# A recommendation tower on one core: ten instead of eight tables by one-hot products, pairs in three chunks, programs written out

## The chip, the core and the metric

One core of a Trainium2 chip runs the whole kernel. The metric is the device time of one execution in microseconds (us); before the change the median of three runs is 423.43 us.

## What is computed

For 2048 samples, 26 embedding rows of 128 numbers are looked up, one from each table. All inner products between the 26 rows, and between each row and the dense features, form the features of a three-layer perceptron. Cut to what matters:

```python
e = jnp.stack([tbl_0[ids[:, 0]], ..., tbl_25[ids[:, 25]]], axis=1)     # 2048 x 26 x 128
sd = jnp.einsum('bfd,bd->bf', e, dense)                               # rows with dense
ss = jnp.einsum('bfd,bgd->bfg', e, e)                                 # rows with rows
z = jnp.concatenate([dense, sd, ss[:, iu, ju]], axis=1)               # 128 + 26 + 325
h = jnp.concatenate([z, dense], axis=1)                               # 607 features
h = jnp.maximum(h @ W_top1 + b_top1, 0.0)                             # 512
h = jnp.maximum(h @ W_top2 + b_top2, 0.0)                             # 256
y = h @ W_top3                                                        # 1
```

Everything is float32. Tables have 1000, 1250, 12500 or 125000 rows.

## The kernel before

The 2048 samples are 16 tiles of 128, 8 pairs of tiles, 4 sets of four tiles.

**Gathered tables.** 18 of the 26 tables are read by GpSimd (POOL): one indirect DMA (line 230) fetches 128 rows of one table for one tile, so 18 for each tile and 288 in all. They land with a sample on each partition; TensorE transposes them in groups of four (`transpose_rows`, line 280), and DVE and ACT copy the groups from PSUM into `embed` (lines 652 and 454).

**One-hot tables.** The eight tables of 1000 rows stay in SBUF, split into a high and a low part (lines 427 and 613). For each set, DVE compares the ids of a table with the row numbers in eight steps (line 639), each giving a 125x512 one-hot matrix in a ring of four, and TensorE multiplies it with the high and the low part (`look_up`, lines 263 and 265). ACT copies the result to `fixed` (line 432) and, tile by tile, to `embed` (`place_fixed`, line 467). A set's look-ups are all done in one piece, in the middle of the set before.

**Pairs.** `gram_half` (line 299) makes the 27x27 products of each sample of half a tile, four samples side by side in the four quarters of the array's columns. ACT and DVE copy them to `slots` (`copy_slots`, `lay_over`) and then to `zpairs` (`move_slots`, lines 491 and 672), where a pair of tiles stands as four chunks of 128 or 96 rows. `first_layer` (lines 310 and 334), `second_layer` (348) and `third_layer` (364) work on 256 samples.

**Order.** Each engine has a program written out by hand. The first and the last set are written out; the two in the middle are one loop body (`Fori`) on each engine. SP loads the tables, then the weights; ACT loads the ids of later sets, half of them in one transfer of 1 MB (line 442).

Of the kernel before, what the change touches and what calls it, by code (L numbers as in the profile page):

```python
# [1 line left out]

# [4 lines left out]
ALU = mybir.AluOpType  # L7
# [8 lines left out]
NF = F + 1  # L16
# [9 lines left out]
OH_ROWS = 1000  # L26
OH_CHUNKS = 8
OH_K = OH_ROWS // OH_CHUNKS
N_IDS = NO // 2
N_STAGED = 4  # L30

ORDER = GATHERED + ONE_HOT + (F,)

HALF = NF // 2
NSLOT = HALF + 1  # L40
LABEL = [(-s) % NF for s in range(NSLOT)] + [(HALF - s) % NF for s in range(NSLOT - 1)]
QUAD = 32
SPQ = 4
KCH = SPQ


def slot_source(row, slot):

    for over, position in ((False, slot), (True, NSLOT + slot)):
        if position < NF and 1 <= (LABEL[position] - LABEL[row]) % NF <= HALF:  # L50
            return position, over
    return None, False
# [10 lines left out]
def build(nc, gather_ids, one_hot_ids, x_t, tables, w1_pairs, w_top1, b1_cols, w_top2, b2_cols, w3_cols,  # L63
          row_numbers, over_mask, identity, out):
    with ExitStack() as ctx:  # L65
# [6 lines left out]

        index_all = sb("index_all", [128, NT, NG], I32)
        index_now = sb("index_now", [128, 4, NG], I32)
        gathered = sb("gathered", [128, 4, NG, D], F32)
        fixed = sb("fixed", [128, NO, SET], F32)
        dense_t = sb("dense_t", [128, B], F32)
        high = [sb(f"high{k}", [OH_K, OH_CHUNKS, D], F32R) for k in range(NO)]
        low = [sb(f"low{k}", [OH_K, OH_CHUNKS, D], F32R) for k in range(NO)]
        ids_row = sb("ids_row", [128, N_IDS, SET], I32)  # L80
        onehot = [sb(f"onehot{i}", [OH_K, SET], F32R) for i in range(4)]
        embed = [sb(f"embed{i}", [128, TILE, NF], F32) for i in range(2)]
# [6 lines left out]
        row_no = sb("row_no", [128, OH_CHUNKS], F32)  # L89
        mask = sb("mask", [128, NSLOT - 1], I32)  # L90
        ident = sb("ident", [128, 128], F32)

        with ExitStack() as preparation:
            table = [sb(f"table{i}", [OH_K, OH_CHUNKS, D], F32, preparation) for i in range(N_STAGED)]
            w1d_last = sb("w1d_last", [128, H1], F32, preparation)


        slots = sb("slots", [128, NSLOT, 64], F32)
# [3 lines left out]

# [3 lines left out]
        acc = ctx.enter_context(nc.psum_tensor("acc", [128, 4, 512], F32))  # L109

        index_loaded = sem("index_loaded")
        row_numbers_loaded = sem("row_numbers_loaded")
        consts_loaded = sem("consts_loaded")
        weights_loaded = sem("weights_loaded")
        dense_loaded = sem("dense_loaded")
        first_ids_loaded = [sem(f"first_ids_loaded{i}") for i in range(N_IDS)]
        ids_loaded = sem("ids_loaded")  # L120
# [26 lines left out]

        block = ctx.enter_context(nc.Block())

        GROUPS = [range(g, min(g + 4, NG)) for g in range(0, NG, 4)]
        NGR = len(GROUPS)
# [641 lines left out]
```

## Time and profile before

| what | value |
|---|---|
| median of three runs | 423.43 us (423.21 to 423.59) |
| the profiled execution | 421.01 us, span 419.2 us |
| PE busy | 339.9 us (81%), 5472 matmuls |
| weight loads (PEld) busy | 272.3 us (65%) |
| DVE busy | 188.7 us (45%) |
| ACT busy | 144.8 us (35%) |
| POOL busy | 294.9 us (70%), 308 instructions |
| mean granted TensorE clock | 0.934 of full speed |

The profiled execution has its own time, 421.01 us, of which the span from the first to the last instruction is 419.2 us. A busy share is an average over stages with different limits, so each stage is looked at by itself. Matmuls are pipelined: a matmul's own duration is longer than its distance to the next one, and it is the distance that adds up.

### The profile page before, as it was taken

To read this page: it belongs to the slowest core of one execution; us is meant where nothing else is said; L and a number is where in the kernel's file an instruction comes from. 1 tells how busy PE (TensorE), PEld (TensorE's weight loads), DVE (VectorE), ACT (ScalarE), POOL (GpSimd) and SP (SyncE) were. 2 spreads that over 40 slices of the span, in tenths; PEclk is the share of its full clock that TensorE was granted. 3 is DMA by queue.
4 is the path that set the end of the run, shared out by engine and by line. 5 is a ranking of instruction groups with operands and counts; after the bars stand their busy time and mean duration, and the time that the engine had idled before them with its cause. 6 is when DMAs were issued, how large, how long until landed. Compare 5 with 4: busy or idle time off the path is not lost.

```text
span 419.2 us, 12733 instructions
## 1 busy us (share of the span) xinstructions
PE 339.9 (81%) x5472; PEld 272.3 (65%) x5472; DVE 188.7 (45%) x443; ACT 144.8 (35%) x282; POOL 294.9 (70%) x308
## 2 busy tenths in 40 slices
PE   0476658479999978979999849889999887789697
PEld 0354436367887857768878638668878666568575
DVE  2388445129992122379951131269862241131220
ACT  1122123437212155274221442245312364173241
POOL 5788777777777777777777777778777777775000
PEclk9999886969999989999999958969999989899989
DMA  5547883723312227224222244224222222221000
GB/s 128 161 162 214 209 218 117 149 59 95 104 47 56 56 56 151 58 69 106 69 53 58 53 104 108 52 53 123 74 52 53 59 54 53 56 53 45 5 0 1
DMA packets 19191, 35.56 MB, mean 85 GB/s; under 512 B 7897, under 2 KB 8537, under 8 KB 19009
## 3 DMA queue, kind: packets, MB, share of 16 engines
q0 software_dynamic: 9216, 18.89, 17.5%
q10 hardware_dynamic: 3888, 7.34, 7.5%
q1 hardware_dynamic: 6034, 8.53, 7.2%
q8 instruction: 45, 0.74, 0.7%
q14 instruction: 8, 0.07, 0.0%
HBM read 34.73 MB, written 0.01 MB: 83 GB/s over the span
## 4 chain that ended last, share of the span: by engine, by line
POOL 69%; issue 21%; PE 6%; DMA 1%; POOLq 1%; DVE 0%; ACT 0%; ACTq 0%
POOL gathered L230 69%; PE acc L348 2%; PE acc L334 2%; PE gram L299 1%; POOL index_now L213 1%; DMA index_all<-in_gather_ids 1%; PE turned L280 1%; DMA gathered<-in_tbl,index_now 1%; PE acc L310 0%; POOLq L65 0%; DVE h L688 0%; PE acc L364 0%; ACT dense_t L515 0%; POOLq L226 0%; POOLq L213 0%
## 5 line engine op out<-in xcount | busy, mean ns | idle before, releaser
L230 POOL DMA_INDIRECT gathered<-in_tbl,index_now x288 | 291.1, 1011 | 85.6 <-issue 85.6
L263 PE MATMUL acc<-onehot,high 125*128 125x512 f32 x256 | 108.4, 424 | 34.4 <-DVE onehot L639 18.5
L639 DVE TENSOR_SCALAR onehot<-ids_row,row_no 125x512 fp32r<-125x512 int32 x256 | 112.1, 490 | 10.4 <-DMA ids_row<-in_one_hot_ids 5.7
L265 PE MATMUL acc<-onehot,low 125*128 125x512 f32 x256 | 104.6, 409 | 0.0
L299 PE MATMUL gram<-embed 128*27 128x27 f32 x4096 | 64.5, 199 | 27.2 <-issue 22.4
L263 PEld LDWEIGHTS acc<-onehot,high 125*128 125x128 f32 x256 | 51.2, 200 | 48.4 <-issue 35.3
L299 PEld LDWEIGHTS gram<-embed 128*27 128x27 f32 x4096 | 50.3, 110 | 49.1 <-issue 44.6
L334 PE MATMUL acc<-zpairs,w1p 128*128 128x256 f32 (+1 forms) x256 | 60.3, 384 | 2.6 <-issue 1.3
L280 PE MATMUL turned<-ident,gathered 128*128 128x128 f32 x288 | 53.0, 307 | 10.9 <-ACT embed L454 6.5
L265 PEld LDWEIGHTS acc<-onehot,low 125*128 125x128 f32 x256 | 51.4, 201 | 9.6
L334 PEld LDWEIGHTS acc<-zpairs,w1p 128*128 128x128 f32 (+1 forms) x256 | 49.1, 193 | 10.4 <-issue 1.7
L652 DVE COPY embed<-turned 128x512 f32<-128x512 f32 (+1 forms) x40 | 26.0, 649 | 48.7 <-PE turned L280 48.5
L280 PEld LDWEIGHTS turned<-ident,gathered 128*128 128x128 f32 x288 | 34.9, 152 | 17.2 <-ACT embed L454 7.0
L454 ACT COPY embed<-turned 128x512 f32<-128x512 f32 (+1 forms) x40 | 25.0, 626 | 51.8 <-PE turned L280 51.7
L432 ACT COPY fixed<-acc 128x512 f32<-128x512 f32 x32 | 18.7, 586 | 52.0 <-PE acc L265 51.9
L681 DVE TENSOR_SCALAR h<-acc,b 128x256 f32<-128x256 f32 x16 | 7.7, 484 | 63.8 <-PE acc L334 63.8
L660 DVE COPY slots<-gram 128x16 f32<-128x16 f32 x32 | 5.6, 175 | 62.9 <-ACT slots L480 55.4
L467 ACT COPY embed<-fixed 128x1024 f32<-128x1024 f32 (+2 forms) x17 | 32.0, 1879 | 0.0
L491 ACT COPY zpairs<-slots 32x256 f32<-32x256 f32 x80 | 30.1, 377 | 3.5 <-DVE slots L661 2.7
L348 PE MATMUL acc<-h,w 128*128 128x256 f32 x128 | 30.8, 397 | 0.0
L348 PEld LDWEIGHTS acc<-h,w 128*128 128x128 f32 x128 | 25.3, 199 | 3.8
L427 ACT CAST high<-table 125x1024 fp32r<-125x1024 f32 x8 | 8.4, 1046 | 49.5 <-DMA table<-in_tbl 49.5
(21 smaller groups left out, 120.7 us busy)
## 6 DMA issues: line engine op xcount, KB each, us to landing
gathered<-in_tbl,index_now POOLq DMA_INDIRECT x288
ids_row<-in_one_hot_ids ACTq DMA_DIRECT2D x16, 256.0 KB, 3.4
table<-in_tbl SPq DMA_DIRECT2D x8, 500.0 KB
ids_row<-in_one_hot_ids ACTq DMA_DIRECT2D x3, 1024.0 KB, 8.9
ids_row<-in_one_hot_ids SPq DMA_DIRECT2D x4, 256.0 KB, 13.2
dense_t<-in_x_t SPq DMA_DIRECT2D x1, 1024.0 KB, 28.7
w1p<-in_w_pairs SPq DMA_DIRECT2D x1, 1024.0 KB, 15.2
w<-in_w_top SPq DMA_DIRECT2D x1, 512.0 KB, 14.1
```

The lines of the kernel that those rows point to most:

```text
L230: nc.gpsimd.indirect_dma_start(gathered[:, m, g, :], None, tables[f], bass.IndirectOffsetOnAxis(ap=index_now[:, m, g:g + 1], axis=0),).the ...
L263: nc.tensor.matmul(acc[:, k % 2, :], high[k][:, c, :], onehot[c % 4][:], start=(c == 0), stop=False)
L265: nc.tensor.matmul(acc[:, k % 2, :], low[k][:, c, :], onehot[c % 4][:], start=False, stop=(c == USED)).then_inc(onehot_used if c < USED el ...
L280: mm = nc.tensor.transpose(turned[parity][:, n, :], gathered[:, m, r, :], ident[:])
L299: mm = nc.tensor.matmul(gram[b][QUAD * j:QUAD * j + NF, NF * i:NF * (i + 1)], rows, rows, start=True, stop=True)
L334: mm = nc.tensor.matmul(acc[:, c % 2, 0:PAIR], w1p[0:k, s, cols], zpairs[a][0:k, s, :], start=False, stop=(s == KCH - 1))
L348: mm = nc.tensor.matmul(acc[:, 2 + o, 0:PAIR], w2[:, c, 128 * o:128 * (o + 1)], h1[:, c, :], start=(c == 0), stop=(c == 3))
L454: nc.scalar.copy(embed[m % 2][:, :, group[0]:group[-1] + 1], turned[0][:, 0:len(group), :].rearrange("p f n -> p n f")).then_inc(turned_ke ...
L467: ins = nc.scalar.copy(embed[m % 2][:, :, r:end], fixed[:, r - NG:end - NG, TILE * m:TILE * (m + 1)].rearrange("p f n -> p n f"))
L491: ins = nc.scalar.copy(zpairs[a][QUAD * q:QUAD * (q + 1), 0:n, 64 * j:64 * (j + 1)], slots[QUAD * j:QUAD * (j + 1), SPQ * q:SPQ * q + n, :])
L639: nc.vector.tensor_scalar(onehot[c % 4][:], ids_row[0:OH_K, k % N_IDS, :], row_no[0:OH_K, c:c + 1], None, ALU.is_equal).then_inc(onehot_re ...
L652: nc.vector.tensor_copy(embed[m % 2][:, :, group[0]:group[-1] + 1], turned[1][:, 0:len(group), :].rearrange("p f n -> p n f")).then_inc(tu ...
```

## The change

- Tables 0 and 4 (1250 rows, ten steps each) join the one-hot tables: 10 tables with 84 steps for a set instead of 8 with 64, and 16 gathers for a tile instead of 18, in four full groups. Gathered groups stand in a ring of ten (2.5 tiles) instead of four tiles.
- `embed` has 32 rows for a sample: the 27, a second copy of the dense row, and copies of the first four. A sample's product is 32x27, and the 351 pairs are placed in 12 slots of 32 rows, so three chunks of 128 rows instead of four.
- All loops are written out. Look-ups 0 and 1 of the next set stand ahead of a pair's first layer; look-ups 2 to 9 stand between the halves of the Gram products of tiles 2 and 3 of a set, and the transposes between look-up steps or between parts of the layers.
- The last pair of tiles goes through the layers as two halves of 128 samples.
- ids are loaded by SP, one table at a time, and the weights after the tables.

The diff, cut to its core:

```diff
-ONE_HOT = (2, 12, 17, 18, 19, 20, 24, 25)
+ONE_HOT = (2, 12, 17, 18, 19, 20, 24, 25, 0, 4)
+CHUNKS = (8,) * 8 + (10,) * 2
...
+RING = 4
+N_STAGED = 3
+N_ROWS = 10
+N_IDS = 3
...
+ORDER = GATHERED + ONE_HOT + (F, F) + GATHERED[0:4]
+NF = len(ORDER)
...
             for k in range(NO):
+                load_ids(k)
+                load_table(k)
...
+                if k == 6:
+                    sp.dma_start(dense_t[:], x_t).then_inc(dense_loaded, 16)
...
+            for group in range(4 * NT):
+                if group >= N_ROWS:
+                    before = group - N_ROWS
+                    pool.wait_ge(turned_ready[before % 2], before // 2 + 1)
+                for n in range(4):
+                    g = 4 * (group % 4) + n
                     nc.gpsimd.indirect_dma_start(
...
-                        mm = nc.tensor.matmul(gram[b][QUAD * j:QUAD * j + NF, NF * i:NF * (i + 1)],
-                                              rows, rows, start=True, stop=True)
+                        mm = nc.tensor.matmul(gram[b][QUAD * j:QUAD * (j + 1), NC * i:NC * (i + 1)],
+                                              sample, sample[:, 0:NC], start=True, stop=True)
...
-            with pe.Fori(1, NB - 1) as t:
-                four_tiles(t)
-            four_tiles(NB - 1, last=True)
...
+            for t in range(NB):
+                if t > 0:
+                    first_layer(2 * t - 1, looked_up=NO * (t + 1), turning=4 * t)
+                gram_half(4 * t, 0)
+                if t > 0:
+                    second_layer(2 * t - 1, turning=4 * t + 1)
+                else:
+                    for g in range(4):
+                        turn(1, g)
+                gram_half(4 * t, 1)
+                if t > 0:
+                    third_layer(2 * t - 1)
+                gram_half(4 * t + 1, 0)
+                gram_half(4 * t + 1, 1)
+                if t == NB - 1:
+                    break
+                look_up(t + 1, 0)
+                look_up(t + 1, 1)
...
+                first_layer(2 * t, looked_up=NO * (t + 1) + 2)
+                pe.wait_ge(act_out, 8 * t + 2)
+                for g in range(4):
+                    look_up(t + 1, 2, chunks=range(2 * g, 2 * g + 2))
+                    turn(4 * t + 2, g)
+                gram_half(4 * t + 2, 0)
+                pe.wait_ge(dve_out, 6 * t + 2)
+                look_up(t + 1, 3)
+                gram_half(4 * t + 2, 1)
+                second_layer(2 * t)
+                look_up(t + 1, 4)
+                third_layer(2 * t)
+                look_up(t + 1, 5)
+                for g in range(4):
+                    look_up(t + 1, 6, chunks=range(2 * g, 2 * g + 2))
+                    turn(4 * t + 3, g)
+                gram_half(4 * t + 3, 0)
+                look_up(t + 1, 7)
+                gram_half(4 * t + 3, 1)
+                look_up(t + 1, 8)
+                look_up(t + 1, 9)
+            v = 2 * (NB - 1)
+            first_layer(v, turning=NT - 2)
+            gram_half(NT - 2, 0)
+            second_layer(v)
+            gram_half(NT - 2, 1)
+            third_layer(v)
+            first_layer(v + 1)
+            second_layer(v + 1)
+            for g in range(4):
+                turn(NT - 1, g)
+            gram_half(NT - 1, 0)
+            gram_half(NT - 1, 1)
+            third_layer(v + 1)
+            first_layer(v + 2)
+            second_layer(v + 2)
+            third_layer(v + 2)
```

On PE, before, the last look-ups of a set are followed by the Gram products of tile 2, which stand without look-ups between their halves (`gram` is the product of one sample, x63 of 64 for half a tile; the names in brackets are the semaphores waited for):

```order
L263 MATMUL acc<-onehot,high 128x512 [waits onehot_ready]
L265 MATMUL acc<-onehot,low 128x512
L299 MATMUL gram<-embed 27x27 [waits turned_kept1,slots_ready,turned_kept0,fixed_placed]
L299 MATMUL gram<-embed 27x27 x63
L299 MATMUL gram<-embed 27x27 [waits slots_ready]
L299 MATMUL gram<-embed 27x27 x7
L280 MATMUL turned<-ident,gathered 128x128 [waits turned_kept1,rows_landed3]
```

On PE in the changed kernel, at tile 3 of the first set, the tile's last transposes (`turned`) stand right ahead of its Gram products, and a look-up follows them:

```order
L290 MATMUL found<-onehot,low 128x512
L299 MATMUL turned<-ident,gathered 128x128 [waits turned_kept1,rows_landed5]
L299 MATMUL turned<-ident,gathered 128x128 x3
L312 MATMUL gram<-embed 32x27 [waits turned_kept1,slots_ready,turned_kept0,fixed_placed]
L312 MATMUL gram<-embed 32x27 x63
L288 MATMUL found<-onehot,high 128x512 [waits onehot_ready,lookup_kept]
L290 MATMUL found<-onehot,low 128x512
```

So a look-up now stands behind half a tile's products, and the transposes moved from inside the second half to ahead of the first. On SP, before, the tables are followed by everything else; the last of them and what comes then:

```order
L188 DMA table<-in_tbl 125x1024 [waits low_ready] x4
L190 DMA ident<-in_identity 128x128
L191 DMA mask<-in_over_mask 128x13
L192 DMA dense_t<-in_x_t 128x2048
L193 DMA w1d<-in_w_top 128x512
```

On SP in the changed kernel, from the seventh table on:

```order
L218 DMA table<-in_tbl 125x1024 [waits low_ready]
L233 DMA dense_t<-in_x_t 128x2048
L211 DMA ids_row<-in_one_hot_ids 128x512 [waits onehot_ready]
L218 DMA table<-in_tbl 125x1024 [waits low_ready]
L211 DMA ids_row<-in_one_hot_ids 128x512 [waits onehot_ready]
L218 DMA table<-in_tbl 125x1280 [waits low_ready]
L211 DMA ids_row<-in_one_hot_ids 128x512 [waits onehot_ready]
L218 DMA table<-in_tbl 125x1280 [waits low_ready]
L234 DMA w1d<-in_w_top 128x512
```

The dense features stand between the seventh and the eighth table, two tables of 125x1280 follow, and the weights come after them.

## Rows read from the trace of the kernel before

**Rows 1.** The page: the chain that ended last, shares of the span by engine.
```profile
POOL 69%; issue 21%; PE 6%; DMA 1%; POOLq 1%; DVE 0%; ACT 0%; ACTq 0%
```

**Rows 2.** By line and form, whole program: busy us, mean ns; idle before, its releaser.
```profile
L230 POOL DMA_INDIRECT gathered<-in_tbl,index_now x288 | 291.1, 1011 | 85.6 <-issue 85.6
...
L299 PE MATMUL gram<-embed 128*27 128x27 f32 x4096 | 64.5, 199 | 27.2 <-issue 22.4 <-ACT embed L467 2.0 <-DVE embed L652 0.5
```

**Rows 3.** Five stretches between starts of look-ups: length, busy time of each engine, PEclk.
```profile
0.00:73.02 73.02, 40.42 (x146) 30.59 (x146) 39.32 (x77) 15.84 (x21) 54.97 (x56) 0.91 0.63 173
73.02:93.42 20.40, 11.38 (x531) 9.03 (x531) 4.74 (x13) 8.36 (x12) 15.66 (x18) 0.83 0.48 105
93.42:181.92 88.50, 80.57 (x1370) 65.22 (x1369) 44.68 (x108) 33.93 (x68) 68.35 (x73) 0.98 0.32 77
181.92:276.46 94.54, 82.45 (x1374) 67.16 (x1369) 44.52 (x108) 34.08 (x68) 72.84 (x78) 0.92 0.30 75
276.46:419.20 142.74, 125.07 (x2065) 100.26 (x2060) 55.40 (x137) 52.63 (x114) 83.06 (x87) 0.94 0.18 49
```

**Rows 4.** Timeline of PE, last gathers: start, us, what [idle before <-releaser].
```profile
363.59 0.99 PE L280 MATMUL turned<-ident,gathered 128*128 128x128 f32 x4 [2.64 <-DMA gathered<-in_tbl,index_now]
```

**Rows 5.** Timeline of PE, look-ups and transposes of the third set.
```profile
186.98 0.40 PE L265 MATMUL acc<-onehot,low 125*128 125x512 f32 x1
...
197.86 0.39 PE L265 MATMUL acc<-onehot,low 125*128 125x512 f32 x1
...
198.10 0.60 PE L280 MATMUL turned<-ident,gathered 128*128 128x128 f32 x4
...
199.00 0.60 PE L280 MATMUL turned<-ident,gathered 128*128 128x128 f32 x4
```

**Rows 6.** Timeline of PE, one pair of tiles through the layers, then Gram products.
```profile
133.10 1.13 PE L310 MATMUL acc<-dense_t,w1d 128*128 128x256 f32 x4
...
141.85 3.62 PE L348 MATMUL acc<-h,w 128*128 128x256 f32 x16
...
145.40 1.78 PE L299 MATMUL gram<-embed 128*27 128x27 f32 x126
```

**Rows 7.** By line and form: weight loads of TensorE.
```profile
L299 PEld LDWEIGHTS gram<-embed 128*27 128x27 f32 x4096 | 50.3, 110 | 49.1 <-issue 44.6 <-ACT embed L467 2.4
...
L364 PEld LDWEIGHTS acc<-h,w 128*1 128x1 f32 x128 | 2.0, 81 | 3.6 <-ACT h L507 2.2 <-DVE h L688 1.1 <-issue 0.2
```

**Rows 8.** Timeline of PE: idle stretches before Gram products and look-ups.
```profile
85.33 0.31 PE L299 MATMUL gram<-embed 128*27 128x27 f32 x7 [5.66 <-issue]
...
98.41 0.47 PE L263 MATMUL acc<-onehot,high 125*128 125x512 f32 x1 [1.03 <-DVE onehot L639]
...
181.30 0.68 PE L299 MATMUL gram<-embed 128*27 128x27 f32 x57 [1.47 <-issue]
...
246.54 0.71 PE L299 MATMUL gram<-embed 128*27 128x27 f32 x41 [3.59 <-issue]
...
249.44 1.51 PE L299 MATMUL gram<-embed 128*27 128x27 f32 x87 [2.19 <-issue]
```

**Rows 9.** The page, DMA queues: packets, MB, share of 16 engines.
```profile
q8 instruction: 45, 0.74, 0.7%
```

**Rows 10.** Timeline of ACT: three of the eight table conversions.
```profile
13.44 1.04 ACT L427 CAST high<-table 125x1024 fp32r<-125x1024 f32 x1 [11.41 <-DMA table<-in_tbl]
...
36.40 1.05 ACT L427 CAST high<-table 125x1024 fp32r<-125x1024 f32 x1 [3.89 <-DMA table<-in_tbl]
...
61.40 1.04 ACT L427 CAST high<-table 125x1024 fp32r<-125x1024 f32 x1 [7.71 <-DMA table<-in_tbl]
```

**Rows 11.** By line and form: copies on ACT and DVE.
```profile
L467 ACT COPY embed<-fixed 128x1024 f32<-128x1024 f32 x15 | 29.8, 1984 | 0.0
...
L491 ACT COPY zpairs<-slots 32x128 f32<-32x128 f32 x20 | 5.9, 296 | 0.2
...
L652 DVE COPY embed<-turned 128x512 f32<-128x512 f32 x32 | 22.2, 692 | 35.2 <-PE turned L280 35.1
```

More of the change, by code:

```diff
@@ L309, in dense_product @@
                 def dense_product(c):
-                    nc.tensor.matmul(acc[:, c % 2, 0:PAIR], w1d[:, 128 * c:128 * (c + 1)], dense,
-                                     start=True, stop=False)
-                if a == 0 and not last:
-                    pe.wait_ge(lookup_kept, NO * (t + 2))
+                    nc.tensor.matmul(hidden_bank(c)[:, 0:wide], w1d[:, 128 * c:128 * (c + 1)], dense, start=True, stop=False)
+                if v > 0:
+                    pe.wait_ge(act_out, 4 * v)
+                    pe.wait_ge(dve_out, 3 * v)
@@ new lines, in copy_slots @@
+            def copy_slots(tile, b):
+                if b == 0 and tile % 2 == 0 and tile > 0:
+                    act.wait_ge(moved_act, tile // 2)
+                    act.wait_ge(moved_dve, tile // 2)
+                act.wait_ge(gram_ready, 2 * tile + b + 1)
+                i0 = 32 * (tile % 2) + 16 * b
+                products = gram[b][:, 0:16 * NC].rearrange("p (i f) -> p f i", f=NC)
+                nc.scalar.copy(slots[:, :, i0:i0 + 16], products[:, 0:2 * SLOTS:2, :]).then_inc(slots_copied, 1)
@@ L589, in _ @@
-                keep_lookup(0, k)
-            act.wait_ge(lookup_kept, NO)
-            place_fixed(0, 0, part=2)
-            load_ids(1)
-            act.wait_ge(weights_loaded, 16 * N_WEIGHTS)
-            four_tiles(0, first=True)
-            with act.Fori(1, NB - 1) as t:
-                four_tiles(t)
-            four_tiles(NB - 1, last=True)
+                    place_fixed(0, 0, NO - 2)
+            place_fixed(0, NO - 2, NO)
+            for g in range(4):
+                keep_turned(0, g)
@@ new lines, in _ @@
+            v = 2 * (NB - 1)
+            for c in (0, 2):
+                hidden(v, c)
+                keep_turned(NT - 2, c)
+            copy_slots(NT - 2, 0)
+            second_layer(v)
+            copy_slots(NT - 2, 1)
+            third_layer(v)
+            move_slots(v + 1)
+            hidden(v + 1, 0)
+            hidden(v + 1, 2)
+            second_layer(v + 1)
+            keep_turned(NT - 1, 0)
+            keep_turned(NT - 1, 2)
+            copy_slots(NT - 1, 0)
+            copy_slots(NT - 1, 1)
@@ new lines, in _ @@
+            v = 2 * (NB - 1)
+            for c in (1, 3):
+                hidden(v, c)
+                keep_turned(NT - 2, c)
+            lay_over(NT - 2, 0)
+            second_layer(v)
+            lay_over(NT - 2, 1)
+            move_slots(v + 1)
+            hidden(v + 1, 1)
+            hidden(v + 1, 3)
+            second_layer(v + 1)
+            keep_turned(NT - 1, 1)
+            keep_turned(NT - 1, 3)
+            lay_over(NT - 1, 0)
+            lay_over(NT - 1, 1)
+            move_slots(v + 2)
```

803 lines of the change are left out of this document (391 added, 412 removed).

## Prediction

> **What bounds the kernel now.** I read the chain of waits first: POOL holds 69% of it and "issue", the time between its gathers, 21% [rows 1]. A gather costs (291.1 + 85.6) / 288 = 1.31 us [rows 2]; 18 for a tile make 94.2 us for a set of four tiles. By this page alone, two gathers less for a tile would save 32 x 1.31 = 42 us. The stretches from the start of one set's look-ups to the next say otherwise [rows 3]: the first such set took 88.5 us, less than the gathers' 94.2, with PE busy 80.6 of it. PE was working off gathers that had landed long before, and the first clear wait for one comes at 363.59 us [rows 4]. So two bounds lie close together: PE paces the first sets, the gathers catch up with it near the end. Taking work from POOL can give 5.7 us a set at most; then PE decides, and this change gives PE more to do.
>
> **PE's work for a set.** A look-up matmul follows the one before after (197.86 - 186.98) / 48 = 0.227 us [rows 5]. Four transposes between two look-up steps cost 0.90 (198.10 to 199.00) less two matmuls, 0.45 us. The first layer of a pair takes 141.85 - 133.10 = 8.75 us for 40 matmul records, 0.219 each; the second 145.40 - 141.85 = 3.55; half a tile's 128 Gram records take about 1.8 us [rows 6]. The third layer hides mostly, I take 0.5.
>
> Before: 128 look-up matmuls 29.0; 72 transposes 8.1; first layers 17.5; second 7.1; third 1.0; eight halves of Gram products 14.4: 77.1 us, against 88.5 measured, so 11.4 of waits, slow clock and friction.
>
> After: 168 look-up matmuls 38.1; 64 transposes 7.2; first layers, 32 records a pair, 14.0; second 7.1; third 1.0; Gram products 14.4 + 1.1: 82.9 us. The 1.1 is for 32 instead of 27 weight columns. A weight load takes 81 ns for one column and 110 for 27 [rows 7], 1.1 ns a column, so 5.6 ns a load; loads come in fours, one for each quarter of the array, side by side (128 records in 1.8 us are 14 ns apart, far less than one load), so 8 halves x 32 fours x 5.6 ns = 1.4, and I take 1.1, as part may hide. The ends are 0 (the five columns hide) and 5.7 (all four in a row).
>
> The Trainium skill says, in "TensorE: Matmul & The Clock Gate", section "LDWEIGHTS (loading the stationary operand)", that a load's time goes with its columns, divided by 1.2 GHz. By it five columns are 4.2 ns, an estimate of 1.1 us a set with fours side by side; the rows' slope agrees with it, and the rule speaks against this part of the change.
>
> Waits. What goes: the ends of the loop body, 3.59 + 2.19 us in Gram products at 246.54 and 249.44, where no semaphore is waited for [rows 8]; and 5.66 us at 85.33, in the middle of a half, behind ACT's transfer of 1 MB of ids (line 442). I read them as waits for code: 45 packets, 0.74 MB, came over an instruction queue [rows 9], and Gram products use up code fastest (64.5 us busy for 4096 records) [rows 2].
>
> The Trainium skill has this in "Runtime: NRT & Kernel Launch", section "Instruction fetch mechanics": a taken branch out of the loaded window forces a fetch before execution goes on. The trace agrees at the loop's end, with its 3.59 and 2.19 us.
>
> What stays: such waits in three halves in a row, as 1.47 us at 181.30 [rows 8]; halves (4t,1), (4t+1,0), (4t+1,1) still stand so; 2.3 a set. DVE's `move_slots` still holds up one-hots as it did at 98.41 (1.03 us), now at two places: 2.0. What is added: at tiles 4t, 4t+2 and 4t+3 the last group is transposed right ahead of the Gram products, which wait for its copy, 0.69 us [rows 11] and two hand-overs: 1.1 each, 3.3 a set. `lay_over` ahead of one-hots: the ring of four holds 1.8 us of look-ups, DVE is away 1.3 to 1.7: 0.5. Sum 8.1; a set takes 82.9 + 8.1 = 91 us. The ends: 87, if half the waits hide, and 95, with all of before's friction.
>
> **The path, stretch by stretch** (span before 419.2).
>
> 1. To the end of set 0's look-ups, before 73.0. Tables decide: conversions start at 13.44 and 36.40, so 5.74 us a table, and the last at 61.40, as weights and dense features ran beside [rows 10]: (61.40 - 36.40) - 3 x 5.74 = 7.8 us lost to 3 MB. After: the seventh table at 13.4 + 6 x 5.74 = 47.9; the eighth 5.74 + 2.6 (1 MB of dense features) later, 56.2; two tables of 1.25 the size, 6.9 each with POOL silent (its ring of 40 is full by 40 x 1.31 + 5 = 57 us): 70.0. From the last table to the end were 11.6 us, of it five groups of transposes at 0.45, 2.3; the other 9.3 and two more steps with longer copies, 1.4, make 10.7. End at 80.7: **+7.7**. Ends: +3 (later tables quicker) and +13 (each 9 us).
>
> 2. To the next look-ups, before 20.4 us. The 5.66 goes; four groups of transposes, no longer inside the last look-up, come on top with two waits for copies (4.2), and tile 1's groups wait for ACT's `place_fixed`, 2.0 us for eight tables [rows 11], 2.5 for ten. Sum 18: **-2.4**. Ends -5 and +2.
>
> 3. Two sets, before 88.5 + 94.5; after 2 x 91: **-1.0**. Ends -9 and +7.
>
> 4. From the last set's look-ups to the end, before 142.7. After: 91, then the tail that no look-up covers: pair 6, tile 15 and two halves. Work: 7.0 + 3.6 (transposes) + 7.6 (Gram) + 3.6 + 1.2, and two halves of 48 records at half of 0.219, 10.5: 33.5. Waits: three times pairs go through `copy_slots`, `lay_over` and 12 copies on ACT, 0.30 us each for 128 columns [rows 11], more for 192, less for 96, with PE empty: 4.6, 3.3, 4.3; copies ahead of Gram products 3.6; four hand-overs between layers 2.6; the end after the last matmul 2.7; slow clock after these gaps 3. Sum 57.6. Together 148.6: **+5.9**. Ends -4 and +12.
>
> Sum: +7.7 - 2.4 - 1.0 + 5.9 = +10.2 us, a span of 429.4. The profiled execution had 421.0 with its 419.2 of span and lies 2.4 under the median of the runs shown, 423.4; against that median the forecast is 423.4 + 10.2, **434 us**, slower by 2.4%.
>
> POOL: 256 x 1.31 = 335 us. It stands still from 57 to 81 with its ring full, then needs 216 x 1.31 = 283 us: tile 15 lands near 367, PE asks for it near 407. Not on the path. DVE was busy 44.7 and ACT 33.9 of a set's 88.5 us [rows 3]; 20 more one-hots, each shorter than PE's 0.45 for a step, and two more look-ups to copy leave both room.
>
> **Rivals.**
> (a) *The spread hides the hand-overs* (faster). With look-ups ahead and behind, copies and code arrive while PE still has work queued, as inside the look-ups of rows 5, where nothing waits: 5 of the 8.1 us go in each of three sets and 6 in the tail, 21 us, so **413 us**. It decides from half of that on, 10.2 us. For it: 3.59, 2.19 and 5.66 go for certain. Against: the last group's copy stands bare between transposes and products, and in the tail no look-up is left.
> (b) *Weight columns one after another*: 4096 x 5.6 = 23 us in place of some 5, **448 us**. Against: 14 ns a record.
> (c) *The ring of ten groups holds gathers back* (each group waits for the one ten before to be transposed, in bursts): one tile late in each set, about 4 us, **444 us**. For: 83.8 of 91 us a set are needed. Against: 23 us of lead at tile 15.
> (d) *Even*: gains and losses cancel, **423 us**.
>
> **How the numbers follow.** Forecast 0.53 (425 to 442), (a) 0.24 (405 to 421), (b) 0.08, (c) 0.08, (d) 0.05, and 0.02 below all of them. Two runs can be told apart from 0.2% on, 0.85 us. Slower: 0.53 + 0.08 + 0.08 = 0.69; same 0.05; faster 0.26. The range leaves out some 0.10 below 412 (the lower half of a) and 0.08 above 447; the forecast's own range is 425 to 442.
>
> **What would show it.** Right: look-ups of set 0 end near 81; look-ups to look-ups about 91 us, with PE, not a gather, at the waits; POOL idle before 81 and again late; about 1.1 us of idle ahead of Gram products behind DVE or ACT copies; no 3.59 or 5.66 us wait for code; gaps of 3 to 5 us behind copies to `zpairs` in the last 58. Wrong: sets of 87 or less, the first stretch unchanged at 73, or PE waiting for gathers; the forecast fails if both first hold.

## The result, and the profile after

The changed kernel took **445.02 us** (median of four runs, 441.58 to 446.35); the kernel before, run beside it, 423.32. The ratio is 1.052, 95% interval 1.044 to 1.061: slower by 21.7 us, where 10.6 (434 against 423.4) was forecast. The sign was right, but the time lies above the forecast's own range of 425 to 442 (inside the outer one, 412 to 447), and half of the loss was not foreseen. Ratios here and below leave out executions more than 1.5% above the fastest of the same kernel, so they are not the quotients of the medians, and for the last four kernels (b_16_split, a_more_onehots, a_tail_whole, a_whole_onehots) they rest on three executions of the kernel before.

The profiled execution of the changed kernel took 446.35 us with a span of 444.5. Its page: busy time by engine, the granted clock in 40 slices, and the chain that ended last, by engine.

```profile
PE 355.8 (80%) x5600; PEld 289.9 (65%) x5600; DVE 212.8 (48%) x493; ACT 176.7 (40%) x352; POOL 261.5 (59%) x269
...
POOL 5777720077777776777774757776756747700000
PEclk9998866998999999989999999979999999779857
...
PE 64%; DMA 12%; DVE 8%; issue 7%; ACT 7%; SPq 1%; ACTq 0%; DVEq 0%
```

POOL, 69% of the chain before [rows 1], is gone from it. In its place stand PE and, with 12%, the loading of the tables. The windows give the same five stretches as [rows 3], the last cut in two where the last look-up's cover ends (stretch and its length; busy time of PE, PEld, DVE, ACT and POOL, with the number of instructions; granted clock; mean DMA share; GB/s):

```profile
0.00:86.85 86.85, 52.52 (x169) 39.78 (x170) 48.70 (x95) 19.05 (x22) 44.55 (x53) 0.86 0.59 165
86.85:104.83 17.98, 11.24 (x546) 9.51 (x544) 4.60 (x12) 11.27 (x17) 13.14 (x14) 0.96 0.23 64
104.83:197.55 92.72, 83.92 (x1389) 68.51 (x1384) 50.18 (x119) 40.85 (x81) 70.03 (x70) 0.98 0.29 79
197.55:290.25 92.70, 83.45 (x1388) 68.21 (x1384) 49.42 (x118) 40.87 (x81) 64.44 (x65) 0.98 0.28 76
290.25:383.31 93.06, 84.41 (x1390) 68.74 (x1385) 47.55 (x114) 40.78 (x81) 63.92 (x65) 0.98 0.25 67
383.31:444.50 61.19, 40.24 (x737) 35.11 (x736) 12.35 (x35) 23.85 (x70) 5.38 (x6) 0.78 0.04 9
```

| stretch | before | forecast | after | forecast missed by |
|---|---|---|---|---|
| 1, to the end of set 0's look-ups | 73.0 | 80.7 | 86.85 | +6.1 |
| 2, to the next look-ups | 20.4 | 18 | 17.98 | 0 |
| 3, two sets | 183.0 | 182 | 185.4 | +3.4 |
| 4, last set and tail | 142.7 | 148.6 | 154.25 | +5.6 |

These are spans of the profiled executions, and their misses sum to 15.1 us. The medians miss by 11.4 (445.02 against 423.4 + 10.2), as the kernel before was profiled 2.4 us under its median and the changed one 1.3 over its own.

The first stretch. ACT's timeline shows when tables had landed (start, us, engine, line, operation, idle before and its releaser); these are conversions 1, 5, 7, 8 and 10:

```profile
13.55 1.04 ACT L452 CAST high<-table 125x1024 fp32r<-125x1024 f32 x1 [11.52 <-DMA table<-in_tbl]
...
37.28 1.04 ACT L452 CAST high<-table 125x1024 fp32r<-125x1024 f32 x1 [4.98 <-DMA table<-in_tbl]
...
52.04 1.05 ACT L452 CAST high<-table 125x1024 fp32r<-125x1024 f32 x1 [5.74 <-DMA table<-in_tbl]
61.35 1.04 ACT L452 CAST high<-table 125x1024 fp32r<-125x1024 f32 x1 [7.78 <-DMA table<-in_tbl]
...
77.09 1.26 ACT L452 CAST high<-table 125x1280 fp32r<-125x1280 f32 x1 [4.49 <-DMA table<-in_tbl]
```

The first five stand 5.9 us apart, where [rows 10] have 5.74. I had the seventh at 47.9, the eighth at 56.2, the tenth at 70.0. SP's queue shows what was asked for meanwhile (start, how long the issue took):

```profile
37.06 0.33 SPq L218 DMA_DIRECT2D table<-in_tbl  x1
37.44 0.33 SPq L233 DMA_DIRECT2D dense_t<-in_x_t  x1
...
59.02 0.33 SPq L218 DMA_DIRECT2D table<-in_tbl  x1
59.40 0.33 SPq L234 DMA_DIRECT2D w1d<-in_w_top  x1
...
60.24 0.43 SPq L236 DMA_DIRECT2D w1p<-in_w_pairs  x1
60.72 6.59 SPq L237 DMA_DIRECT2D w<-in_w_top  x1
```

All weights were asked for from 59.40 on, right behind the tenth table's request and before the ninth had landed, so 1.5 MB of them ran beside the last two tables. The dense features, 1 MB, were asked for at 37.44 and landed 17.4 us later, so they ran beside the seventh and the eighth.

In the sets and the tail, PE's timeline shows these waits (the idle time in brackets stands before the instruction):

```profile
99.46 1.52 PE L312 MATMUL gram<-embed 128*32 128x27 f32 x128 [1.29 <-issue]
103.19 1.71 PE L312 MATMUL gram<-embed 128*32 128x27 f32 x119 [2.21 <-issue]
...
127.82 0.36 PE L312 MATMUL gram<-embed 128*32 128x27 f32 x21 [0.93 <-ACT embed L465]
...
166.88 0.47 PE L288 MATMUL found<-onehot,high 125*128 125x512 f32 x1 [1.01 <-DVE onehot L634]
...
389.14 2.93 PE L346 MATMUL acc<-zpairs,w1p 128*128 128x256 f32 x6 [3.79 <-ACT zpairs L500]
...
411.08 2.93 PE L346 MATMUL acc<-zpairs,w1p 128*128 128x128 f32 x12 [2.55 <-ACT zpairs L500]
...
425.18 1.93 PE L312 MATMUL gram<-embed 128*32 128x27 f32 x128 [2.41 <-issue]
...
433.96 2.93 PE L346 MATMUL acc<-zpairs,w1p 128*128 128x128 f32 x12 [2.17 <-ACT zpairs L500]
```

The 5.66 and the 3.59 us of [rows 8] have gone; waits of 1.3 and 2.2 us without a releaser stand in the three halves in a row, the copies ahead of Gram products cost 0.9 to 1.1, and the tail has its three waits for `zpairs`. The packet records bear out that PE waits for code where no releaser stands: each of the ten such waits of the changed kernel ends 1.3 to 1.6 us behind the end of a packet of 16384 bytes on the instruction queue, while the waits for copies ahead of Gram products end 7 us or more behind one. No wait of PE for a gather is left. POOL instead waited for PE to free its groups, nine times, the longest in the first stretch:

```profile
POOL gathered L270 <- PE turned L299: 50.8, 9, 28.3
```

### The profile page after: what moved, and what is told of

The parts are those of the page before. It is cut to its first block, busy times and chain, and to the rows that moved or that the text cites. A ratio compares the mean times of both kernels' runs of the same rounds, so it can differ in the third digit from the quotient of the medians.

```text
span 444.5 us, 12697 instructions
## 1 busy us (share of the span) xinstructions
PE 355.8 (80%) x5600; PEld 289.9 (65%) x5600; DVE 212.8 (48%) x493; ACT 176.7 (40%) x352; POOL 261.5 (59%) x269
## 4 chain that ended last, share of the span: by engine, by line
PE 64%; DMA 12%; DVE 8%; issue 7%; ACT 7%; SPq 1%; ACTq 0%; DVEq 0%
PE found L288 14%; PE found L290 12%; PE gram L312 12%; DMA table<-in_tbl 12%; PE acc L362 7%; PE acc L346 6%; PE turned L299 6%; PE found L346 5%; DVE onehot L634 4%; ACT zpairs L500 2%; DVE zpairs L666 2%; PE found L326 2%; ACT embed L465 1%; PE acc L326 1%; DVE embed L643 1%
## 5 line engine op out<-in xcount | busy, mean ns | idle before, releaser
L270 POOL DMA_INDIRECT gathered<-in_tbl,index_all x256 | 260.4, 1017 | 127.8 <-issue 75.0
L288 PE MATMUL found<-onehot,high 125*128 125x512 f32 x336 | 147.4, 439 | 39.9 <-DVE onehot L634 39.2
L634 DVE TENSOR_SCALAR onehot<-ids_row,row_no 125x512 fp32r<-125x512 int32 x336 | 147.0, 491 | 16.7 <-PE found L290 16.1
L290 PE MATMUL found<-onehot,low 125*128 125x512 f32 x336 | 140.3, 418 | 0.0
L288 PEld LDWEIGHTS found<-onehot,high 125*128 125x128 f32 x336 | 69.1, 206 | 63.8 <-issue 46.1
L312 PE MATMUL gram<-embed 128*32 128x27 f32 x4096 | 55.1, 199 | 32.2 <-issue 18.2
L290 PEld LDWEIGHTS found<-onehot,low 125*128 125x128 f32 x336 | 69.0, 205 | 12.7
L312 PEld LDWEIGHTS gram<-embed 128*32 128x32 f32 x4096 | 46.8, 114 | 43.2 <-issue 41.2
L480 ACT COPY embed<-fixed 128x1280 f32<-128x1280 f32 (+2 forms) x20 | 39.9, 1997 | 0.1
L500 ACT COPY zpairs<-slots 32x192 f32<-32x192 f32 (+1 forms) x108 | 35.8, 332 | 6.6 <-DVE slots L656 4.1
L299 PEld LDWEIGHTS turned<-ident,gathered 128*128 128x128 f32 x256 | 31.6, 142 | 10.2 <-issue 3.9
L493 ACT COPY slots<-gram 128x192 f32<-128x192 f32 x32 | 10.2, 318 | 63.8 <-PE gram L312 63.8
L465 ACT COPY embed<-turned 128x512 f32<-128x512 f32 x46 | 26.9, 589 | 17.5 <-PE turned L299 17.4
L362 PE MATMUL acc<-h,w 128*128 128x256 f32 (+1 forms) x144 | 31.4, 361 | 0.0
L346 PEld LDWEIGHTS acc<-zpairs,w1p 128*128 128x128 f32 x108 | 22.1, 233 | 12.0 <-ACT zpairs L500 9.7
## 6 DMA issues: line engine op xcount, KB each, us to landing
dense_t<-in_x_t SPq DMA_DIRECT2D x1, 1024.0 KB, 17.4
```

The source lines that it names most:

```text
L270: nc.gpsimd.indirect_dma_start(gathered[:, group % N_ROWS, n, :], None, tables[GATHERED[g]], bass.IndirectOffsetOnAxis(ap=index_all[:, gro ...
L288: nc.tensor.matmul(found[q % 2][:], high[k][:, c, :], onehot[step % RING][:], start=(c == 0), stop=False)
L290: nc.tensor.matmul(found[q % 2][:], low[k][:, c, :], onehot[step % RING][:], start=False, stop=(c == CHUNKS[k] - 1)).then_inc(onehot_used, 1)
L299: mm = nc.tensor.transpose(turned[group % 2][:, n, :], gathered[:, group % N_ROWS, n, :], ident[:])
L312: mm = nc.tensor.matmul(gram[b][QUAD * j:QUAD * (j + 1), NC * i:NC * (i + 1)], sample, sample[:, 0:NC], start=True, stop=True)
L346: mm = nc.tensor.matmul(hidden_bank(c)[:, 0:wide], w1p[:, s, 128 * c:128 * (c + 1)], z, start=False, stop=(s == KCH - 1))
```

## Experiments

Twelve kernels ran. Times are medians, with the lowest and highest run, and ratios to the kernel before as run beside them. Theory W, put forward with the first runs: weights and dense features beside the tables lengthened the first stretch. Theory S: the tables' own channels do. Both had a part: neighbours cost time, and they did so because the tables ran on few channels.

### a_loads_late: weights and dense features behind the tables

```diff
-                    sp.dma_start(dense_t[:], x_t).then_inc(dense_loaded, 16)
+                    sp.dma_start(dense_t[:, 0:TILE], x_t[:, 0:TILE]).then_inc(dense_loaded, 16)
...
+            sp.wait_ge(table_loaded[(NO - 1) % N_STAGED], 16 * ((NO - 1) // N_STAGED + 1))
             sp.dma_start(w1d[:], w_top1[0:D, :]).then_inc(weights_loaded, 16)
...
+            sp.dma_start(dense_t[:, TILE:], x_t[:, TILE:]).then_inc(dense_rest, 16)
```

> The changed kernel, but w1d, b1, w1p, w2, b2, w3 and all of the dense features except the first 128 columns are asked for only when the tenth table has landed. Theory W (the first stretch came out 6.2 us longer than forecast because 3 MB of weights and dense features ran beside the last five tables): the ten conversions of tables on ACT follow one another in 5.5 to 6.5 us each, the last starts near 68 instead of 77.1, the look-ups of set 0 end near 79 instead of 86.9; part of it is given back while PE or ACT waits for weights ahead of the first layer; time near 438. Rival S (each table is set by its own channels and by the look-ups ahead of it, whatever runs beside): the last conversion stays at 75 to 78, time 445 or longer.

Measured: 439.41 us (437.68 to 439.70), ratio 1.039 [1.033, 1.046]. Conversions 7, 8 and 10:

```profile
48.18 1.05 ACT L458 CAST high<-table 125x1024 fp32r<-125x1024 f32 x1 [4.80 <-DMA table<-in_tbl]
54.92 1.05 ACT L458 CAST high<-table 125x1024 fp32r<-125x1024 f32 x1 [5.21 <-DMA table<-in_tbl]
...
68.15 1.27 ACT L458 CAST high<-table 125x1280 fp32r<-125x1280 f32 x1 [4.61 <-DMA table<-in_tbl]
```

The last conversion came 8.9 us earlier, at the 68 of theory W; the look-ups ended at 76.84, 10.0 us earlier, and the sets behind took 93.4 and 93.0 as before the edit. The medians differ by 5.6 us. The fifth conversion, ahead of the dense features, came only 1.2 us earlier (36.04 for 37.28), the eighth 6.4 and the ninth 9.1. So some 5.2 us of the 8.9 came on while the dense features ran beside, which I had counted as 2.6, and 2.6 with the weights, which I had counted as nothing.

### a_split_loads: each table by two transfers

```diff
-                sp.dma_start(table[k % N_STAGED][:, 0:CHUNKS[k], :],
-                             tables[ONE_HOT[k]].rearrange("(p c) d -> p c d", c=CHUNKS[k])
-                             ).then_inc(table_loaded[k % N_STAGED], 16)
+                for rows in (slice(0, 112), slice(112, OH_K)):
+                    sp.dma_start(table[k % N_STAGED][rows, 0:CHUNKS[k], :],
+                                 tables[ONE_HOT[k]].rearrange("(p c) d -> p c d", c=CHUNKS[k])[rows]
+                                 ).then_inc(table_loaded[k % N_STAGED], 16)
```

> The changed kernel, but each table is loaded by two transfers, of partitions 0 to 111 and 112 to 124, in place of one of 125. In the trace at most five packets of a table were in flight at once. Theory S (these five channels set the pace of the tables, 5.5 us each and 6.2 to 9.5 for those with others beside): with more channels a table lands in under 4 us, the conversions follow at the pace of PE's look-ups or of the ids, some 4 to 5 us, the last starts near 55, set 0's look-ups end near 65: time 420 to 427. Rival W (the bytes of all loads together set the pace): the last conversion at 70 to 77, time 438 to 446.

Measured: **423.51 us** (420.64 to 425.19), ratio 1.003 [0.998, 1.007]: the whole loss of the change is gone. Conversions 7 and 10, and the windows of the first stretch and the two sets:

```profile
37.56 1.05 ACT L453 CAST high<-table 125x1024 fp32r<-125x1024 f32 x1 [3.59 <-DMA table<-in_tbl]
...
54.20 1.27 ACT L453 CAST high<-table 125x1280 fp32r<-125x1280 f32 x1 [3.16 <-DMA table<-in_tbl]
```

```profile
0.00:63.04 63.04, 44.34 (x170) 34.13 (x171) 46.96 (x95) 19.07 (x22) 48.25 (x53) 0.97 0.90 226
...
80.75:173.77 93.02, 84.34 (x1390) 69.00 (x1384) 50.33 (x119) 40.91 (x81) 70.36 (x70) 0.96 0.30 79
173.77:266.50 92.73, 83.52 (x1388) 68.08 (x1385) 49.60 (x118) 40.92 (x81) 64.50 (x65) 0.98 0.29 76
```

The first stretch fell from 86.85 to 63.04, and nothing else moved. Its DMA share rose from 0.59 to 0.90. In the changed kernel's packet records, five packets of 4096 bytes (one partition's part of a table) are in flight on SP's queue for 22.1 us of the first stretch, and six or more for only 2.8. With the split, six or more are in flight for 18.8 us, eleven or more for 10.8. So a transfer of 125 rows was moved by few engines, and the split put more of them to work. Moving the weights behind the tables as well then brings little: the first stretch of a_split_spread, below, has both edits and takes 60.73 us against 63.04. That two transfers in place of one help by their number alone was not tried apart; eleven or more packets at once are more than two fives.

The Trainium skill has the rule in "DMA: Bandwidth & Descriptors", section "Why a DMA increments its semaphore by 16 and not by 1": a transfer uses the largest number of engines up to 16 that divides the outer size of both its sides. By it 125 rows use 5 engines, 112 rows 16 and 13 rows 13; the trace agrees, with its five packets in flight before the split and more than ten at times after it.

### b_split_loads: the same edit on the kernel before

The same split of the table's transfer in the kernel before.

> The kernel before, each table loaded by two transfers, of partitions 0 to 111 and 112 to 124. Theory S (the packets of one table go through five channels, which sets the pace of the first stretch before the change too): set 0's look-ups end near 55 in place of 73.0. Whether the end moves is open between two: the gathers, which start at the same time and need 94.2 us a set, bind (rival G of this run: PE then waits for rows from the third set on, time 412 to 420), or PE still paces (time 405 to 409).

Measured: 420.72 us (418.47 to 421.90), ratio 0.994 [0.990, 0.997]. The first stretch ended at 48.70, 24 us earlier, and 2 us of that reached the end (0.7 us outside the 412 to 420 of rival G). A line of PE's waits (total, times, longest), a row of its timeline and the window of the second set say where it went:

```profile
PE turned L282 <- DMA gathered<-in_tbl,index_now: 29.9, 6, 10.2
```

```profile
338.70 0.69 PE L282 MATMUL turned<-ident,gathered 128*128 128x128 f32 x2 [10.18 <-DMA gathered<-in_tbl,index_now]
```

```profile
163.42:263.48 100.06, 85.18 (x1374) 68.95 (x1369) 45.14 (x108) 33.94 (x68) 77.15 (x82) 0.89 0.29 74
```

Rival G held in its mechanism: POOL's 18 gathers a tile bind. The first stretch of 73 us was, in the kernel before, time in which POOL got ahead; taking it away only moves the wait to the gathers.

### b_written and b_16_split: the loop and the gathers by themselves

```diff
-            with pe.Fori(1, NB - 1) as t:
+            for t in range(1, NB - 1):
```

(the same on POOL, ACT and DVE), and for the second kernel, with split loads too:

```diff
-                for g, f in enumerate(GATHERED):
+                for g, f in enumerate(GATHERED[0:16]):
```

> The kernel before with its loop of two sets written out on POOL, PE, ACT and DVE, nothing else changed. Theory (the waits at the end of the loop body are code fetched behind a branch, and so is the wait of 5.66 us at 85.33): the gaps of 3.59 and 2.19 us at the sets' ends go, the sets take 88 to 90 us, until the gathers bind (94.2 us for a set) and hand part of it back at the last tiles: time 418 to 422. Rival (the same code arrives at the same pace without a branch): the gaps stay within 1 us in sum, time 423 to 425.

> The kernel before with its loop written out, tables by two transfers each, and the last two of 18 gathers of each tile left out (those rows are zeros, so two features are left out of the output): POOL's relief without the two added look-ups, 32 chunks and columns of the change. Theory (POOL binds right behind PE, and with both eased PE's 128 look-up matmuls a set decide): sets of 85 to 88, the first stretch near 55, time 386 to 396; against a_split_spread that puts the price of two more look-ups at 20 us or more, four times 18 steps of 0.454 less what they cover. Rival (PE's waits for code and copies fill what is freed): time 405 or more.

b_written took 419.28 us (417.29 to 421.01), ratio 0.993 [0.989, 0.997]. Two rows of PE in the kernel before, ahead of the third set's look-ups, then four of b_written:

```profile
272.07 2.05 PE L299 MATMUL gram<-embed 128*27 128x27 f32 x128 [1.08 <-issue]
...
275.63 0.90 PE L299 MATMUL gram<-embed 128*27 128x27 f32 x57 [1.50 <-issue]
```

```profile
83.86 0.31 PE L299 MATMUL gram<-embed 128*27 128x27 f32 x7 [4.98 <-issue]
...
245.97 0.88 PE L299 MATMUL gram<-embed 128*27 128x27 f32 x56 [0.32 <-issue]
...
268.55 1.92 PE L299 MATMUL gram<-embed 128*27 128x27 f32 x128 [2.18 <-issue]
272.28 0.48 PE L299 MATMUL gram<-embed 128*27 128x27 f32 x20 [1.80 <-issue]
```

Of 3.59 + 2.19 us at the loop's end 0.32 is left, at 245.97, so these waits went with the branch. But the waits for code ahead of the look-ups grew, from 1.08 + 1.50 to 2.18 + 1.80 in the third set and from 0.80 + 1.47 to 1.36 + 2.17 in the second, and over the two sets waits for code fell only from 11.0 to 9.5 us. The sets took 90.4 and 90.9, not under 90. So the time was as expected, and theory and rival are each half right: the wait at the branch goes, and most of it comes back at other Gram products. Of the 5.66 us 4.98 stayed, so that wait is none of the loop's; the 1 MB transfer of ids is still in this kernel, which fits the prediction's reading but was not tried by itself.

b_16_split took 389.34 us (389.15 to 390.32), ratio 0.923 [0.911, 0.935]. Two features of each sample are zeros in it. The total is as expected; the sets are not:

```profile
0.00:49.39 49.39, 35.07 (x145) 27.11 (x145) 38.61 (x77) 15.77 (x21) 36.59 (x38) 1.00 0.92 232
...
163.19:253.66 90.47, 82.78 (x1372) 67.14 (x1369) 44.84 (x108) 33.71 (x68) 70.00 (x74) 0.93 0.33 76
253.66:387.60 133.94, 121.63 (x2064) 98.28 (x2060) 54.77 (x137) 52.61 (x114) 68.89 (x73) 0.96 0.18 44
```

A set took 90.5 and not 85 to 88, though it has 40 look-up matmuls less than the changed kernel's 92.7. From start to start PE's work in these two sets was 81.8 and 83.6 us, not the 77.1 that I had summed for before; the changed kernel's is 84.2 to 84.6, as its first layers take 13.6 where these take 17.7, and its transposes 7.1 where these take some 10. In a set the two more look-ups are nearly paid for. They aren't at the end. The first stretch is 11 us shorter than a_split_spread's below, but PE then waits 7.7 us for gathered rows, and the second set's look-ups start at 72.90 against 74.59. The last stretch is 20 us shorter (133.94 against 153.79): PE's gaps over 0.25 us sum to 7.5 here and to 24.8 there, and its look-ups take 31.4 us against 41.5. The order of the work differs there too, so these 20 us are not the price of the look-ups alone.

### a_short_tables: what the added chunks cost

```diff
-CHUNKS = (8,) * 8 + (10,) * 2
+CHUNKS = (8,) * 8 + (2,) * 2
```

> The changed kernel with tables 9 and 10 cut to 250 rows (2 chunks in place of 10), so 16 of 84 look-up steps of each set and 1 MB of loads are left out; the output leaves out the ids above. Theory (PE paces the sets, a step costs its two matmuls of 0.227 us and nothing hides it): sets of 92.7 - 7.3 = 85.4, set 0's look-ups end some 14 us earlier, near 73: time near 445 - 14 - 3 x 7.3 = 409. Rival (waits, not matmuls, fill the set, and the added steps lie in them): sets of 88 to 92 and a time of 420 or more.

Its runs lay between 422.37 and 434.95, median 430.7. The profile is of the run of 430.89 us, with a granted clock of 0.901 against 0.919 in the shortest, so neither the time nor its windows settle the price of a step. From the start of the second set's look-ups to their end, and from there to the next:

```profile
91.39:149.58 58.19, 55.11 (x753) 44.58 (x746) 35.10 (x84) 21.64 (x46) 44.91 (x43) 0.97 0.36 89
149.58:186.70 37.12, 26.50 (x610) 21.95 (x608) 8.19 (x20) 18.63 (x36) 28.21 (x30) 0.78 0.27 65
```

In the changed kernel these take 66.89 and 25.83 us. So in this execution sixteen steps less took 8.7 us out of the look-ups (7.3 was expected) and added 11.3 behind them, at a clock of 0.78; in the next set it was 3.4 out and 4.1 added (63.26 and 30.18 us against 66.63 and 26.07). In both sets the first layer waits 2.8 us for `zpairs`, where the changed kernel has no such wait: the last two look-ups had covered that copy. That a step costs just its matmuls, and that the sets got no shorter, as the rival has it, is not shown.

### a_gram27 and a_half_gathers: two terms that I had argued

```diff
-                        mm = nc.tensor.matmul(gram[b][QUAD * j:QUAD * (j + 1), NC * i:NC * (i + 1)],
-                                              sample, sample[:, 0:NC], start=True, stop=True)
+                        mm = nc.tensor.matmul(gram[b][QUAD * j:QUAD * j + NC, NC * i:NC * (i + 1)],
+                                              sample[:, 0:NC], sample[:, 0:NC], start=True, stop=True)
```

> The changed kernel with 27 weight columns and 27 output rows for each Gram product, as before the change; rows 27 to 31 of each quarter stay zero, so the pairs that they carry are left out of the output. My term (1.1 us a set for five more columns): Gram products go from 55.1 us busy to about 54, the sets to 91.6, time near 440. Rival (the columns hide, the loads of four quarters run side by side): sets at 92.7 within 0.5, time as the changed kernel's, 441 to 446. Rival (b) of the prediction, one after another, would give sets near 87 and a time near 422.

Measured: 443.49 us (440.94 to 445.63), sets of 92.30 and 92.98 against 92.72 and 92.70. A load takes 107 ns where 32 columns take 114, Gram products took 13.9 and 14.0 us a set against 14.2 and 14.4, and nothing of it shows in the sets: 185.3 us for the two against 185.4. Rival (b) of the prediction is excluded, and my 1.1 us a set was too much.

```diff
-                for n in range(4):
+                for n in range(2):
                     g = 4 * (group % 4) + n
```

> The changed kernel with 2 of the 4 gathers of each group left out (their rows are zeros), so half of POOL's work is gone. Theory (POOL is off the path in the changed kernel, PE is the bound): the sets stay at 92.7 us within 0.7, the time at 443 to 446 unless gathers slowed the tables in the first stretch, which then shows there alone, by up to 4 us. Rival (c) of the prediction (the ring of ten groups holds gathers back and costs about 4 us a set): sets of 89, time near 432.

Measured: 436.71 us (435.92 to 438.23), 8.3 less. The first stretch gave 3.7 of it, as allowed for; but the sets took 91.1 and 92.0 and the last stretch 150.5 against 154.25, where my theory had no change beyond 0.7. PE waited for no gather in the changed kernel, so it isn't the ring of rival (c). What shows is PE's own time from start to start in a set's Gram products: 12.7 and 13.3 us in place of 14.2 and 14.4. Half of the gathered rows are zeros here, and whether the gathers or the zeros do it wasn't tried apart.

### a_split_spread, a_more_onehots, a_tail_whole, a_whole_onehots: do the waits pay?

First, beside split loads and late weights, one look-up between two Gram halves:

```diff
                 gram_half(4 * t + 1, 0)
+                if t < NB - 1:
+                    look_up(t + 1, 0)
                 gram_half(4 * t + 1, 1)
```

> The changed kernel with three edits: tables loaded by two transfers each, weights and most of the dense features behind the tenth table, and the first look-up of the next set moved between the two halves of the Gram products of tile 4t+1. Theory (a wait for code comes where three halves stand in a row, 3.4 us a set): the gaps of 1.1 to 1.5 and 2.0 to 2.2 us in these halves fall to under 1 us in sum, and a set takes 90 in place of 92.7; with the first stretch of some 60 us, time near 412. Rival (code arrives late wherever Gram products stand, or the look-up between costs as much in one-hots that are not ready): sets of 92 to 93.5, time 418 to 421.

Measured: 416.09 us (412.59 to 416.84), ratio 0.984 [0.978, 0.989], between theory and rival. The sets took 90.98 and 91.61. The waits within Gram products fell from 3.3 and 3.5 us a set to 1.4 and 1.9, not under 1, and 1.7 and 1.2 us for one-hots stood at a new place.

On top of it a longer ring of one-hots (with two groups of gathered rows less, for the room), the last pair as a whole, and both:

```diff
-RING = 4
+RING = 6
...
-N_ROWS = 10
+N_ROWS = 8
...
-        N_UNITS = NP + 1
+        N_UNITS = NP
...
-            first_layer(v + 1)
-            second_layer(v + 1)
             for g in range(4):
                 turn(NT - 1, g)
             gram_half(NT - 1, 0)
             gram_half(NT - 1, 1)
+            first_layer(v + 1)
+            second_layer(v + 1)
             third_layer(v + 1)
-            first_layer(v + 2)
-            second_layer(v + 2)
-            third_layer(v + 2)
```

> As a_split_spread, with a ring of 6 one-hots in place of 4 (and 8 groups of gathered rows in place of 10, for the room). Theory (the waits of 1.0 us for one-hots at DVE's move_slots come from the ring of four, 1.8 us of look-ups): these two waits a set go below 0.3 each, sets of 89.5 in place of 91.0 and 91.6, time near 412. Rival (fewer groups of rows hold the gathers back, or DVE is late for longer than six steps): sets of 91 or more, time 416 to 420.

> The changed kernel with split loads, late weights and the look-up between the Gram halves (as a_split_spread), and the last pair taken as one whole pair in place of two half pairs: tile 15 is transposed and multiplied right behind pair 6. Theory (the tail that no look-up covers costs its empty waits and the slow clock behind them, so one chain of copies and layers less is worth more than what the halves hide): from the last set's look-ups to the end 144 to 148 us in place of 153.8, time 406 to 411. Rival (the halves hide the copies of tile 14 behind tile 15): 153 to 158 us, time 416 to 420.

> Both edits of a_tail_whole and a_more_onehots in one kernel. Theory (they act at different places and add up): the sum of both gains, time 402 to 408. Rival (one of them is given back by the clock or by the gathers): no better than the better one of the two.

a_more_onehots: 409.41 us (408.97 to 409.87), ratio 0.970 [0.958, 0.982]. Its sets took 91.1 and 88.5; 1.3 us of waiting for one-hots stayed in the first, 2.0 us of its gain lie ahead of the sets, and its last stretch is 2.2 us longer. a_tail_whole: 409.23 us (408.51 to 409.84), ratio 0.969 [0.957, 0.981]; from the last set's look-ups to the end 149.4 in place of 153.8, so it gained less than the theory's 144 to 148. Both together: **402.12 us** (399.42 to 402.95), ratio 0.954 [0.943, 0.966], the fastest kernel here with the full output. Its windows:

```profile
0.00:58.15 58.15, 41.67 (x170) 32.25 (x171) 45.51 (x95) 19.09 (x22) 46.78 (x42) 1.00 0.81 217
...
162.98:251.58 88.60, 82.80 (x1391) 66.91 (x1385) 49.98 (x120) 41.14 (x82) 68.10 (x67) 1.00 0.33 81
251.58:398.38 146.80, 121.19 (x2192) 98.89 (x2184) 59.36 (x144) 62.24 (x134) 81.28 (x82) 0.95 0.21 51
```

## Why the prediction went as it did

**The bound** was read right: two limits close together, and with the gathers eased PE decides. b_split_loads shows the one limit (29.9 us of waiting for rows), the changed kernel's sets the other.

**Stretch 1 is the step that failed.** The term "+7.7" measured +13.8, outside its ends of +3 and +13. I took [rows 10] as a pace of 5.74 us a table, one MB of dense features as 2.6 us, and let the weights cost nothing, since they come behind the tables in the code. They are asked for before the last tables land. Against a_loads_late the dense features cost some 5.2 us and the weights 2.6. With neither beside the tables the forecast of the conversions holds: the seventh at 48.18 (47.9), the tenth at 68.15 (70.0 less the 2.6, 67.4). That the pace itself was a limit of the transfer's shape, not of the bytes, I hadn't seen: it hid 24 us.

**Stretch 2** came out at 17.98 for 18, in part by luck. The 5.66 went, but 1.29 + 2.21 us of waits for code stand where 1.05 stood, and the terms that the prediction names (5.66 off, 4.2 and 0.5 on) make 19.4 of the 20.4, not 18. PE waited 3.0 us for ACT's copies.

**Stretch 3**, 92.7 a set for 91. The waits were right in sum: 8.1 and 8.5 us of gaps, for 8.1; code took 3.3 to 3.5 in place of 2.3 (b_written, where only the loop is written out, has 3.5 and 4.0 there), the copies ahead of Gram products 2.9 in place of 3.3. The work, from each matmul's start to the next less these gaps, was 84.2 and 84.6, for 82.9. From start to start, a set's 168 look-up matmuls took 42.0 and 41.5 us, 0.25 each, where I had 0.227 from an unbroken run [rows 5]. Each run behind other work starts 0.1 to 0.2 us late, and the run behind the code waits starts at a lower clock (the look-ups' tile, window of the first 16; column seven here is PEclk):

```profile
104.83:109.70 4.87, 4.87 (x16) 3.67 (x16) 0.00 (x0) 0.00 (x0) 0.79 0.18 45
```

Gram products, 15.5 in the sum, took 14.2 and 14.4: the 1.1 for columns was not there. A load did get longer, 107 ns for 27 columns and 114 for 32, but it hid. The rule of the Trainium skill that the prediction cites ("TensorE: Matmul & The Clock Gate", section "LDWEIGHTS (loading the stationary operand)") gives 0.83 ns a column. The rows' slope was 1.1, and these two loads differ by 1.4 a column, so "agrees" said too much.

**Stretch 4**, +11.5 for +5.9: the last set took 93.1, the tail 61.2 for 57.6. Its waits for `zpairs` (3.79, 2.55, 2.17) were smaller than the 4.6, 3.3 and 4.3 of the sum; its last Gram products waited 4.5 us for code, a term that the sum does not have, so the waits together came to the 21.1 us of the sum, by luck. What failed is the work: 40.1 us where the sum has 33.5 and 3 more for the slow clock. Its first layers took 21.7 us for 14.0 (7.0 for pair 6, and two thirds of the 10.5). Behind the waits for `zpairs` they began at the lower level of the clock, 0.50 of full speed, 1.2 GHz (pair 6, then the first half):

```profile
389.14:391.86 2.72, 2.72 (x6) 2.08 (x7) 0.00 (x0) 2.67 (x2) 0.94 (x1) 0.50 0.19 53
411.08:413.80 2.72, 2.72 (x12) 2.72 (x13) 0.00 (x0) 0.37 (x1) 0.00 (x0) 0.50 0.00 0
```

The slow clock behind empty waits was sized too small.

**The rivals.** (a), the spread hides the hand-overs, did not come: the sets kept their 8 us of gaps, and in the last stretch, whose tail no look-up covers, the changed order (a_split_spread) has some 17 us more of them than b_16_split. (b) is excluded by a_gram27, (d) by the time. (c) is excluded by the changed kernel itself, where PE waits for no gather; that its 444 us comes nearest to the measured 445.02 is luck. **POOL off the path** holds for waits, yet half the gathers less still saved 8.3 us.

## What to carry to other kernels

A load phase's pace per table is not a property of the bytes until the number of packets in flight has been looked at; ask which requests are issued before the last one that matters has landed, not which stand behind it in the code. Where two limits lie close together, easing one is worth what the other leaves: splitting the loads gave 2 us to the kernel bound by gathers and 21.5 to the one bound by TensorE. Work that is taken out may be what covered a copy: price its cover too (2.8 us a set in a_short_tables), with the slow clock behind the empty wait, as in the tail here. A branch that is written out takes its own wait for code away, but look where the next burst of small instructions then waits.

## What was not expected of the hardware

One transfer of 125 rows kept five packets in flight; 112 and 13 rows raised that to more than ten for 10.8 us of the stretch, and the DMA share of the stretch from 0.59 to 0.90. Waits for code in Gram products stay without any branch (4.98 us in b_written, 1.1 to 2.4 us in the changed kernel), and where one is taken away, at the loop's end, those behind it grow. Halving the gathers shortened PE's Gram products by some 1.3 us a set, though PE never waited for a gather; whether the gathers left out or the zeros in their place did it is open.
